# Two attention layers and their feed-forwards on eight cores: another order of the first layer's steps, and token-major routed down projections

## The chip, the cores and the metric

The kernel runs on all eight cores of one Trainium2 chip, as one program with different data. A time is the device time of the slowest core in microseconds. The profile records one execution, and its page shows the slowest core of it. Engines are TensorE (PE, its weight loads PEld), VectorE (DVE), ScalarE (ACT), GpSimd (POOL) and SyncE (SP), the last of which only issues DMAs here.

## The reference

Input x has 32 batches of 128 tokens with 128 features, ctx the same shape. Cut to what matters:

```python
x = x + xattn0(layernorm(x), ctx)      # 16 heads of 8, softmax, biases on q and k
x = x + ffn0(layernorm(x))             # 128 -> 352 -> 128, quantised by maxima over ALL of x
x = x + xattn1(layernorm(x), ctx)      # 16 heads, causal-like mask
x = x + moe(layernorm(x))              # 16 experts of 128, top 4 of each token, and a shared expert

def moe(x):
    logits = x @ gate_w.T;  sel = top_k(logits + expert_bias, 4)
    g = scatter(softmax(logits[sel]))                       # tokens x 16, four of them not zero
    routed = sum(g[:, e:e+1] * ((silu(x @ w1[e].T) * (x @ w3[e].T)) @ w2[e].T) for e in range(16))
    return routed + (silu(x @ sw1.T) * (x @ sw3.T)) @ sw2.T
```

## The kernel before

Each core owns four batches (512 tokens). The first feed-forward quantises by the largest absolute value of the whole normalised x, so every core computes the first attention layer for all 32 batches, its own first, and then only its own four for the rest. No core talks to another.

**The first layer (layer(0)).** A hand-written software pipeline with a step counter s from -12 to 36; step s works on batch s in its score part, on batch t_ = s - 3 (TL = 3) in its transposed scores, on o = s - 4 in its value product and output transposes, on o - 1 in its output projection. Each engine has its own loop over s with its own order inside a step, tied by semaphores. In one step, for the batches named:
- TensorE, `scores(s, half)`, two halves (L581, row-tiled pairs): the scores from which VectorE takes the maxima. Both halves use banks 0 and 1, so the next pair waits for the maximum of the one before.
- VectorE, `maxima(s, half)` (L970): the largest score of each head and token.
- TensorE `turn_maxima` (L612), ScalarE `keep_maxima` (L819) and `store_maxima` (L826, a DMA that puts a 4 KB row into the operand QDW). `scores_T(b, 0)` waits for that row.
- TensorE, `scores_T(t_, g)` for four head groups g (L600), two banks in turn; ScalarE `probs(t_, g)` (L813) takes the exponential.
- TensorE `product_v(o)` (L627, 32 column-tiled products), ScalarE `keep_out_T` (L832), TensorE `turn_out` (L639), VectorE `invert` (L948) and `scale_out` (L955), TensorE `turn_normed` (L649), ScalarE `keep_out_F` (L837), TensorE `project_out` (L653), VectorE `residual` (L978).
- One piece a step, four a chunk of four batches: K (step 4c-5, L548), V (4c-4, L553), XT (4c-3, L544) and Q (4c-2, L557); ScalarE keeps each (`keep_piece`), VectorE makes a low part of K and Q (`make_low`, L931) and spreads K over four heads (`spread_k`, L941).
- VectorE also takes the statistics of new and of finished batches (`stats_in`, `stats_out`, L135) and a maximum of each finished chunk (`chunk_max`, L991). GpSimd normalises chunks, adds a bias and splits the expert weights into two 16-bit parts. SyncE moves K and Q through DRAM scratch.

The order inside a TensorE step is scores(s,0), product_v, turn_maxima, turn_normed, scores_T 1 and 2, scores(s,1), turn_out, a K or Q piece, project_out, scores_T 3, a V or XT piece, and scores_T 0 of the next step's batch. `warm(n)` (L1163) issues n products of a constant that nobody reads ("idle products"; each has two records); the kernel has them in many places.

**The last stage (moe).** Everything lies feature-major: a product has 128 features or hidden units on the partitions and the core's 512 tokens as columns. 16-bit pairs of high and low parts stand for 32-bit operands, so each projection is three products (`split_product`, L1625). `gate_up(j)` makes six for expert j, ScalarE the silu (L1725), VectorE the product HU (L1793). The gates are transposed (L1701) and spread over all partitions by a product with a selection matrix (`spread_gates`, L1676), VectorE multiplies them in (`gate`, L1802), ScalarE casts the high part (L1735), GpSimd subtracts to get the low part (L1619), and `down_mm` adds three products of 512 columns to one PSUM bank, which from the start also holds the transposed X. ScalarE copies that bank (L1758) and one DMA stores it. Gate/up runs AHEAD = 7 experts ahead, the downs lag by three.

## Time and profile before

| | |
|---|---|
| median of 3 runs | 292.87 us (292.39 to 296.58) |
| profiled execution, its time | 291.72 us |
| its span on the slowest core | 289.9 us |
| spans of the eight cores | 285.1 to 289.9 us |
| PE / PEld busy | 270.0 / 159.9 us |
| DVE / ACT / POOL busy | 222.8 / 186.0 / 160.2 us |

The span is the time from the first to the last instruction of the slowest core; what lies around it makes the difference to its time. Matmul records are pipelined and overlap, so a busy PE isn't a full one: the interval between the starts of two products says more. The granted clock of TensorE (PEclk) is a share of its full speed.

### The profile page before, as it was taken

Reading aid. Unit: us, or ns where it says so; the run is one execution under the profiler, and the core shown is the slowest. Engines: PE = TensorE matmul, PEld = TensorE weight load, DVE = VectorE, ACT = ScalarE, POOL = GpSimd, SP = SyncE. Lnnn points to the kernel's source line nnn. Section 1 sums busy time; section 2 is a strip of 40 time slices with the busy share of each in tenths; the row PEclk is TensorE's granted clock in tenths of the full one; section 3 lists DMA queues with packets and bytes.
Section 4 is the critical chain, followed back from the end, with each engine's and each line's share of the span. In section 5 each row is a group of like instructions: output and inputs, shape, how many; then the busy total and the mean of one; then the engine's idle time right before and its main releaser. Section 6 shows DMA issues by size and latency. Waiting matters only on the chain. (4 is left out here: it accounts for less than half of the span.)

```text
span 289.9 us, 6946 instructions; the slowest of 8 cores (285.1 to 289.9 us)
## 1 busy us (share of the span) xinstructions
PE 270.0 (93%) x2451; PEld 159.9 (55%) x2456; DVE 222.8 (77%) x467; ACT 186.0 (64%) x397; POOL 160.2 (55%) x220
## 2 busy tenths in 40 slices
PE   8798999999999999999999987879899898999995
PEld 8564464655555564565645784238773357644442
DVE  3597578989999989899898865999759216778673
ACT  6328567877878777877878547993231573556653
POOL 9179708069789796999192414983055002107771
PEclk9999589999999999999999999999999999999999
DMA  6766544546654655574420000000004000000000
GB/s 136 222 165 166 147 156 102 170 109 188 176 148 121 193 150 170 141 208 122 128 57 5 2 0 2 1 0 3 0 0 107 6 2 0 2 1 1 2 0 36
DMA packets 26004, 24.27 MB, mean 84 GB/s; under 512 B 4145, under 2 KB 23794, under 8 KB 25970
## 3 DMA queue, kind: packets, MB, share of 16 engines
q1 hardware_dynamic: 21072, 18.91, 24.4%
q0 software_dynamic: 1008, 3.34, 3.7%
q10 hardware_dynamic: 3890, 1.57, 2.3%
q8 instruction: 20, 0.33, 0.4%
q14 instruction: 14, 0.11, 0.2%
HBM read 16.33 MB, written 7.34 MB: 82 GB/s over the span
## 5 line engine op out<-in xcount | busy, mean ns | idle before, releaser
L970 DVE TENSOR_REDUCE M<-PS 128x8 bf16<-128x1024 f32 x72 | 87.5, 1221 | 16.5 <-PE PS L581 15.7
L813 ACT ACTIVATE PT<-PS 128x512 f32<-128x512 f32 x144 | 82.9, 594 | 15.9 <-PE PS L600 13.6
L600 PE MATMUL PS<-QDW,KPB 97*128 97x512 f16 x144 | 49.2, 391 | 2.1 <-ACT PT L813 1.2
L1163 PE MATMUL PS<-onesf 128*128 128x128 f32 x312 | 43.1, 286 | 1.4 <-DVE onesf L1151 1.1
L1163 PEld LDWEIGHTS PS<-onesf 128*128 128x128 f32 x312 | 39.3, 199 | 3.5 <-issue 2.3
L627 PE MATMUL PS<-PT,VR 128*25 128x128 f32 x1152 | 39.9, 280 | 0.1
L627 PEld LDWEIGHTS PS<-PT,VR 128*25 128x25 f32 x1152 | 29.3, 105 | 9.7 <-issue 9.0
L581 PE MATMUL PS<-KD,HL 32*128 32x512 f16 x144 | 28.6, 394 | 3.4 <-DVE M L970 1.8
L1619 POOL TENSOR_TENSOR HLE<-HE,HH 128x512 f16<-128x512 f32 x15 | 17.3, 1157 | 19.2 <-ACT HH L1735 19.1
L164 POOL TENSOR_TENSOR RSTD<-VAR,CONST 128x3 f32<-128x3 f32 (+2 forms) x5 | 3.9, 777 | 38.4 <-DVE VAR L159 37.4
L438 POOL TENSOR_SCALAR NWT<-STATS 128x4 f32<-128x4 f32 x14 | 2.8, 197 | 40.1 <-DVE STATS L135 40.1
L581 PEld LDWEIGHTS PS<-KD,HL 32*128 32x128 f16 x144 | 6.8, 91 | 32.5 <-DVE M L970 17.2
L832 ACT COPY OT<-PS 128x256 f32<-128x256 f32 x36 | 13.4, 372 | 16.5 <-PE PS L627 16.5
L600 PEld LDWEIGHTS PS<-QDW,KPB 97*128 97x128 f16 x144 | 15.9, 111 | 8.0 <-ACT PT L813 3.7
L948 DVE RECIPROCAL REC<-PS 128x16 f32<-128x16 f32 x36 | 9.0, 250 | 13.3 <-PE PS L639 13.2
L789 ACT ACTIVATE HL<-PS,packed 128x512 f16<-128x512 f32 x17 | 11.7, 689 | 9.7 <-PE PS L548 7.7
L135 DVE BATCH_NORM_STATS2 STATS<-X 128x6 f32<-128x256 f32 x34 | 14.2, 421 | 4.1 <-DMA X<-in_x 4.0
L1532 ACT ACTIVATE SL<-PS,SWX 128x512 f32<-128x512 f32 (+1 forms) x24 | 16.6, 754 | 0.5 <-remote 0.5
L639 PE MATMUL PS<-packed,OT 128*128 128x128 f32 x72 | 15.7, 300 | 0.2 <-ACT OT L832 0.2
L653 PEld LDWEIGHTS PS<-packed,OF 128*128 128x128 f32 x72 | 11.9, 191 | 6.4 <-issue 5.7
L1793 DVE TENSOR_TENSOR HU<-PS,SLE 128x512 f32<-128x512 f32 x17 | 11.5, 689 | 4.8 <-PE PS L1625 4.7
L439 POOL TENSOR_TENSOR NWT<-NWT,CONST 128x4 f32<-128x4 f32 x14 | 14.3, 1022 | 1.2
(223 smaller groups left out, 569.6 us busy)
## 6 DMA issues: line engine op xcount, KB each, us to landing
k_scratch<-HL SPq DMA_DIRECT2D x27, 128.0 KB, 3.1
q_scratch<-HL SPq DMA_DIRECT2D x27, 128.0 KB, 2.8
KPB<-k_scratch SPq DMA_DIRECT2D x9, 384.0 KB
QDW<-q_scratch SPq DMA_DIRECT2D x36, 96.0 KB
CX<-in_ctxT SPq DMA_DIRECT2D x9, 256.0 KB, 4.5
X<-in_x SPq DMA_DIRECT2D x6, 256.0 KB, 4.8
w_raw<-in_w POOLq DMA_DIRECT2D x6, 256.0 KB, 4.2
w_raw<-in_w POOLq DMA_DIRECT2D x3, 320.0 KB, 3.9
```

The source lines that it names most:

```text
L135: return nc.vector.bn_stats(STATS[:, which, b:b + 2, :].rearrange("p j s -> p (j s)"), X[:, b:b + 2, :].rearrange("p j d -> p d j"))
L439: link(nc.gpsimd.tensor_tensor(r, v, CONST[:, 1, :], ALU.pow))
L581: ins = nc.tensor.matmul(bank[at + k], HL[rows, u, q_hi, tok], KD[rows, u, :, tok], start=first, stop=True, tile_position=(rows.start, 0))
L600: nc.tensor.matmul(bank[2 + g % 2], KP[u][0:MROW + 1, g, tok], QD[u][0:MROW + 1, g, :, tok], start=first, stop=True).then_inc(st_mm, 1)
L627: ins = nc.tensor.matmul(bank[4][32 * c:32 * c + VS, half * S:(half + 1) * S], values[:, start:start + VS], PT[:, b % 2, n // HG, n % HG * ...
L639: ins = nc.tensor.transpose(bank[6][:, half * S:(half + 1) * S], OT[:, b % 2, half * S:(half + 1) * S], identf)
L813: nc.scalar.activation(PT[:, b % 2, g, :], bank[2 + g % 2], ACT.Exp, scale=SCALE).then_inc(exped, 1)
L832: nc.scalar.copy(OT[:, b % 2, :], bank[4][:, 0:2 * S]).then_inc(ot_kept, 1)
L970: nc.vector.tensor_reduce(M[:, b % 2, 2 * HG * half:2 * HG * (half + 1)], PS[:, at:at + 1024].rearrange("p (h t) -> p h t", t=S), AX.X, AL ...
L1163: nc.tensor.matmul(at, onesf[:, :], onesf[:, :], start=True, stop=True)
L1532: nc.scalar.activation(SL[0:rows, m % RING, :], bank[m % 2][0:rows, :], ACT.Silu, scale=SWX[0:rows, i:i + 1]).then_inc(silu, 1)
L1619: return engine.tensor_tensor(HL[:, j % SLOTS, :], hidden(j), HH[:, j % SLOTS, :], ALU.subtract)
```

## The change

First layer, the order inside a step. TensorE: scores_T 0 moves from the end of the step before to right behind scores(s,0); turn_maxima moves behind scores_T 1; scores_T 2 moves behind scores(s,1); all pieces stand between turn_out and project_out. Ten idle products are added, six at the end of step 2 and four in the middle of step 3. ScalarE: the last exponential of a batch opens the next step, all pieces of later chunks are kept right behind it, and the maxima row of batch s-2 (not s-1) is stored, after exponential 0. VectorE: the spread of K moves one step later, the chunk maximum one step earlier, and the statistics move between the two maxima or behind them.

Last stage. The routed down projections take the hidden units as the stationary operand and w2 as the moving one, so each gives 128 tokens x 128 features: per expert four batches of three products with 128 columns. The gate is then one number per partition. VectorE adds gate times result to a running sum Y for three batches; the fourth goes to a bank of its own, from which ScalarE takes a scaled copy and GpSimd adds it. Spreading, transposing and multiplying in the gates go, also the selection matrix. The shared expert's down projection stays feature-major, in two halves of 256 columns; Y is transposed on top of it, and each half is copied and stored by its own engine and queue. Ten idle products stand at the head instead of two and the four products with X.

The core of the diff:

```diff
@@ layer(0), TensorE
+                            if alive(t_):
+                                scores_T(t_, 0)
                             if alive(o):
                                 product_v(o)
-                            if alive(s - 1):
-                                turn_maxima(s - 1)
                             if alive(o - 1):
                                 turn_normed(o - 1)
                             if alive(t_):
                                 scores_T(t_, 1)
-                                scores_T(t_, 2)
+                            if alive(s - 1):
+                                turn_maxima(s - 1)
                             if alive(s):
                                 scores(s, 1)
+                            if s == TL:
+                                warm(WARM_SECOND, bank[4][:, 3 * P:4 * P])      # 4
+                            if alive(t_):
+                                scores_T(t_, 2)
...
                             for c, p in at_step.get(s, []):
-                                if c < 2 or p in (K_PIECE, Q_PIECE):
-                                    piece(c, p)
+                                piece(c, p)
...
+                            if s == TL - 1:
+                                warm(WARM_FIRST, bank[4][:, 3 * P:4 * P])       # 6
                             if alive(t_):
                                 scores_T(t_, 3)
-                            for c, p in at_step.get(s, []):
-                                if c >= 2 and p in (V_PIECE, XT_PIECE):
-                                    piece(c, p)
-                            if alive(t_ + 1):
-                                scores_T(t_ + 1, 0)
@@ layer(0), ScalarE
+                            if alive(t_ - 1):
+                                probs(t_ - 1, 3)
                             for c, p in at_step.get(s - 1, []):
-                                if c >= 2 and p in (V_PIECE, XT_PIECE):
+                                if c >= 2:
                                     keep_piece(c, p)
+                            if alive(t_):
+                                probs(t_, 0)
+                            if s > TL + 1 and alive(s - 2):
+                                store_maxima(s - 2)
                             if alive(o):
                                 keep_out_T(o)
                             if alive(s - 1):
                                 keep_maxima(s - 1)
+                                if s <= TL:
+                                    store_maxima(s - 1)
                             if alive(o - 1):
                                 keep_out_F(o - 1)
...
                             if alive(t_):
-                                probs(t_, 3)
-                            if alive(t_ + 1):
-                                probs(t_ + 1, 0)
+                                probs(t_, 1)
+                                probs(t_, 2)
@@ layer(0), VectorE, between maxima(s, 0) and maxima(s, 1)
-                                if c != 1 and s == (nb if c == chunks else 4 * c - 3 if c else -8):
+                                if c != 1 and s == (nb if c == chunks else 4 * c - 2 if c else -8):
                                     spread_k(c)
...
+                            if s >= CB:
+                                for b in stats_step.get(s, []):
+                                    stats_in(b)
+                            for c in range(chunks - 1):
+                                if s == min(4 * c + CB + TL + 6, LAST - 2):
+                                    chunk_max(c)
@@ moe, TensorE
+                        def routed_down(j):
+                            k, out = j % SLOTS, ybanks[j % len(ybanks)]
+                            pe.wait_ge(hid_lo, j + 1)
+                            if j >= len(ybanks):
+                                pe.wait_ge(summed, j - len(ybanks) + 1)
+                            for b in range(OB):
+                                tok = slice(b * S, (b + 1) * S)
+                                to = out[:, b * D:(b + 1) * D] if b in TOGETHER else apart
+                                if b == OB - 1 and j:
+                                    pe.wait_ge(taken, j)
+                                matmul(to, HH[:, k, tok], W2[0][:, j, :], True, False)
+                                matmul(to, HH[:, k, tok], W2[1][:, j, :], False, False)
+                                ins = matmul(to, HL[:, k, tok], W2[0][:, j, :], False, True)
+                            ins.then_inc(down, 1)
...
-                        warm(WARM_HEAD, idle)
+                        warm(WARM_HEAD + 8, idle)
...
+                        for j in range(E):
+                            if j in gate_up_at:
+                                gate_up(gate_up_at[j])
+                            routed_down(j)
+                        shared_down()
+                        for half in range(2):
+                            turn_sum(half)
@@ moe, ScalarE, GpSimd, VectorE
+                        def take(j):
+                            act.wait_ge(down, j + 1)
+                            nc.scalar.activation(GY[:, j % 2, :], apart, ACT.Copy,
+                                                 scale=G[:, OB - 1, j:j + 1]).then_inc(taken, 1)
...
+                        def add_apart(j):
+                            pool.wait_ge(taken, j + 1)
+                            nc.gpsimd.tensor_tensor(Y[:, OB - 1, :], GY[:, j % 2, :], (Y if j else X)[:, OB - 1, :],
+                                                    ALU.add).then_inc(summed_apart, 1)
...
+                        def add_expert(j):
+                            dve.wait_ge(down, j + 1)
+                            for b in TOGETHER:
+                                before = X[:, b, :] if j == 0 else Y[:, b, :]
+                                ins = nc.vector.scalar_tensor_tensor(Y[:, b, :], ybanks[j % len(ybanks)][:, b * D:(b + 1) * D],
+                                                                     G[:, b, j:j + 1], before, ALU.mult, ALU.add)
```

AHEAD is 6 now, and a gate/up pair stands ahead of downs 0 to 3, 5 to 7 and 9 to 12.

## Rows read from the trace of the kernel before

**Rows 1.** Spans and mean granted clock of the cores.
```profile
core 0: 289.9 us, clock 0.982
core 5: 285.1 us, clock 1.000
```
**Rows 2.** Windows, busy us by engine, clock, DMA share: core 0 twice, then core 4.
```profile
30.00:35.00 5.00, 4.95 (x42) 2.28 (x43) 2.23 (x3) 2.96 (x7) 4.59 (x6) 0.50 0.49 139
...
80.00:100.00 20.00, 19.60 (x242) 11.45 (x241) 18.42 (x36) 15.42 (x37) 17.08 (x29) 1.00 0.53 148
...
25.00:30.00 5.00, 2.72 (x11) 0.96 (x11) 2.78 (x3) 2.89 (x7) 4.46 (x9) 1.00 0.42 103
```
**Rows 3.** Timeline of core 5, first layer: start, duration, instruction.
```profile
33.55 0.39 PE L581 MATMUL PS<-KD,HL 32*128 32x512 f16 x2
...
98.54 0.39 PE L581 MATMUL PS<-KD,HL 32*128 32x512 f16 x2
...
98.85 1.07 PE L627 MATMUL PS<-PT,VR 128*25 128x128 f32 x32
...
100.56 0.52 ACTq L826 DMA_DIRECT2D QDW<-MT  x1
100.58 0.58 ACT L813 ACTIVATE PT<-PS 128x512 f32<-128x512 f32 x1
...
101.63 1.05 PE L553 MATMUL PS<-packed,CX 128*128 128x128 f32 x8
...
102.52 0.38 PE L600 MATMUL PS<-QDW,KPB 97*128 97x512 f16 x1
...
104.81 1.38 DVE L941 TENSOR_SCALAR KD<-HL,packed 128x512 f16<-128x512 f16 x4
...
106.11 1.21 DVE L970 TENSOR_REDUCE M<-PS 128x8 bf16<-128x1024 f32 x1
...
106.36 0.38 PE L600 MATMUL PS<-QDW,KPB 97*128 97x512 f16 x1
...
107.37 0.39 PE L581 MATMUL PS<-KD,HL 32*128 32x512 f16 x2 [0.63 <-ACT PT L813]
...
137.77 0.39 PE L581 MATMUL PS<-KD,HL 32*128 32x512 f16 x2
```
**Rows 4.** Groups by line, core 5, 33.55 to 137.77: busy, mean ns, idle before.
```profile
L970 DVE TENSOR_REDUCE M<-PS 128x8 bf16<-128x1024 f32 x48 | 58.6, 1220 | 7.7 <-PE PS L581 7.1
...
L581 PE MATMUL PS<-KD,HL 32*128 32x512 f16 x96 | 18.6, 384 | 2.5 <-DVE M L970 1.8 <-ACT PT L813 0.6
```
**Rows 5.** The chain that ended last, core 0: start, duration, what.
```profile
271.03 1.94 PE PS L1625 x9
...
286.82 0.59 ACT YT L1758
```
**Rows 6.** Timeline of core 0, TensorE.
```profile
207.89 0.62 PE L1506 MATMUL PS<-WDT,HQ 128*128 128x128 bf16 x8
...
245.56 1.13 PE L1685 MATMUL PS<-packed,X 128*128 128x128 f32 x8 [0.47 <-PEq L339]
246.53 0.61 PE L1163 MATMUL PS<-onesf 128*128 128x128 f32 x4
...
248.71 0.39 PE L1625 MATMUL PS<-XHR,experts_hi 128*128 128x512 f16 x1
```
**Rows 7.** Groups by line, core 0, from 248 us: busy, mean ns, idle.
```profile
L1619 POOL TENSOR_TENSOR HLE<-HE,HH 128x512 f16<-128x512 f32 x15 | 17.3, 1157 | 19.2 <-ACT HH L1735 19.1
...
L1793 DVE TENSOR_TENSOR HU<-PS,SLE 128x512 f32<-128x512 f32 x17 | 11.5, 689 | 4.8 <-PE PS L1625 4.7
...
L1725 ACT ACTIVATE SLE<-PS 128x512 f32<-128x512 f32 x17 | 10.1, 595 | 6.7 <-PE PS L1625 6.4
L1735 ACT CAST HH<-HE 128x512 f16<-128x512 f32 x16 | 9.8, 614 | 8.0 <-DVE HE L1802 7.9
...
L1625 PEld LDWEIGHTS PS<-HH,experts_hi 128*128 128x128 f16 x17 | 1.7, 98 | 2.0
```
**Rows 8.** The maxima row's DMA, all 36 of core 0.
```profile
DMA to landing us min/median/max: 1.6/2.6/5.3
```
**Rows 9.** Timeline of core 5, TensorE, steps 3 and 4.
```profile
25.20 0.38 PE L600 MATMUL PS<-QDW,KPB 97*128 97x512 f16 x1 [0.43 <-DMA QDW<-MT]
...
27.29 0.39 PE L581 MATMUL PS<-KD,HL 32*128 32x512 f16 x2
...
29.45 0.39 PE L581 MATMUL PS<-KD,HL 32*128 32x512 f16 x2
```

More of the change, by code:

```diff
@@ L1038, in _ @@
                                 invert(o)
+                            if s <= nb and alive(o - 3):
+                                stats_out(o - 3)
                             if alive(o - 1):
@@ L1042, in _ @@
                                     stats_out(o - 1)
-                            for b in stats_step.get(s, []):
-                                stats_in(b)
+                            if s < CB:
+                                for b in stats_step.get(s, []):
+                                    stats_in(b)
                             if OB - 1 in stats_step.get(s, []):
@@ L1564, in moe @@
             SHARED = E
-            AHEAD, DOWN_LAG = 7, 3
-            GATE_UP_STEPS = (0, 1, 2, 4, 6, 8, 10, 12, 13, 15)
-            RING = AHEAD + 2
-            SLOTS = 4
-            SPREAD_ROWS = P
-            BY_DVE = (EN - 2, EN - 1)
-            by_pool = [j for j in range(EN) if j not in BY_DVE]
+            AHEAD = 6
+            GATE_UP_STEPS = (0, 1, 2, 3, 5, 6, 7, 9, 10, 11, 12)
+            HU_SLOTS = 3
+            SLOTS = AHEAD + 3
             PARTS = [slice(0, (OB - 1) * S), slice((OB - 1) * S, TOK)]
             PART_BATCHES = [range(OB - 1), range(OB - 1, OB)]
-            gate_ups_at = [[AHEAD + GATE_UP_STEPS.index(j)] if j in GATE_UP_STEPS else [] for j in range(EN)]
+            gate_up_at = {j: AHEAD + n for n, j in enumerate(GATE_UP_STEPS)}
+            downs_behind = {AHEAD + n: [j] for n, j in enumerate(GATE_UP_STEPS)}
+            downs_behind[EN] = []
+            for j in range(E):
+                if j not in gate_up_at:
+                    last = AHEAD - 1 + sum(step < j for step in GATE_UP_STEPS)
+                    downs_behind[last if last < EN - 1 else EN].append(j)
+            for n in downs_behind:
+                downs_behind[n].sort()
             with ExitStack() as own:
@@ L1679, in down_mm @@
-                        def down_mm(j):
-                            k = j % SLOTS
-                            low_made(pe, j)
-                            split_product(ybank[:, :], W2, j, HH[:, k, :], HL[:, k, :], False, j == EN - 1).then_inc(down, 1)
-                        for b in range(OB):
-                            nc.tensor.matmul(ybank[:, b * S:(b + 1) * S], X[:, b, :], identf, start=b == 0,
-                                             stop=False, skip_group_check=True)
-                        warm(WARM_HEAD, idle)
+                                pe.wait_ge(ex, 1)
@@ L1765, in _, with make_low @@
                         part_power(pool, FINAL, final_root)
[L1766 to L1771 removed]
+                        def make_low(j):
                             pool.wait_ge(hid_hi, j + 1)
```

222 lines of the change are left out of this document (97 added, 125 removed).

## The prediction

> **What bounds the kernel now.** I read the spans and clocks of the cores first. The slowest core takes 289.9 us, core 5 takes 285.1 [rows 1]; every core runs the same program. The windows say where the slowest core loses it: between 28 and 38 us its granted clock is about half, while core 4, with more idle time on TensorE just before, keeps 1.00 [rows 2]. The 4.8 us between core 0 and core 5 are almost all of that dip: the score pair that opens step 5 is 4.2 us later on core 0. The profiled execution took 291.72 us, 1.82 over its span; the median of the runs shown is 292.87.
>
> Next the first layer, in the rows of core 5, which has no dip. From the score pair of 33.55 us (step 5) to that of 137.77 (step 29) lie 24 steps in 104.22 us: 4.34 a step, 17.37 for a round of four [rows 3]. In the step that begins at 98.54 TensorE never waits: 4.29 us of products and of gaps of about 0.1 us on both sides of the row-tiled score pairs (98.54 to 98.85, where the pair itself is 0.21) [rows 3]. In the next step it does wait: the transposed scores issue at 106.36, the next pair only at 107.37, because VectorE's second maximum began at 106.11 behind the four-part spread of K (104.81, 1.38 us). That step takes 4.54. So the first layer is bound by TensorE's own order, with VectorE close behind and ahead of it once a round. Grouped by line, the score pairs of that stretch sat idle 2.5 us in all, the maxima 7.7 [rows 4].
>
> Last the chain that ended last: from 245.5 to 286.8 us it is TensorE alone, products of 512 columns at 1.94/9 = 0.2155 us each, without a gap; then a ScalarE copy (0.59) and the output DMA, until 289.9 [rows 5].
>
> **The mixture of experts.** Durations and issue intervals are those of [rows 5 to 7].
> - Removed from the chain: 16 gate-spreading products, 16 x 0.2155 = 3.45 us, and the gates' transposes with the gap ahead, 0.43.
> - The down projections go from three products of 512 columns (0.647 us an expert) to twelve of 128, each with its own weights. The nearest row is the quantised down projection: eight products of 128 columns with 128-column 16-bit weights in 0.62 us, the last lasting about 0.22, so (0.62 - 0.22)/7 = 0.057 us each [rows 6]. Twelve make 0.69, so 16 experts add 16 x 0.04 = 0.7 us. The lower bound is 512-column speed (0.054 each, no cost). The upper bound is a weight load that is never hidden, 0.098 us, the mean of the weight-load row [rows 7]: 12 x (0.098 - 0.054) x 16 = +8.4 us. I take 0.057, the row of the same shape.
> - The Trainium skill, "TensorE: Matmul & The Clock Gate", section "Back-to-back issue gap", gives about 81 ns per product in a stream of load-and-multiply pairs of 128 columns. By it the 192 products would take 15.6 us instead of 10.9. The trace's own row of this shape, 57 ns, speaks against it, but is eight products long; rival 2 below is that case, by bounds of this trace.
> - Head: the four products that put X into the output bank (1.13 us) go, eight more idle ones come. Four records of idle product span (0.61 - 0.28)/3 = 0.11 us each and a product has two records, so 8 x 0.22 = 1.78 us. The transposes of x wait behind them: +0.6 us until the first expert product (248.71 now). Cover is absent here, as this is TensorE's queue.
> - The other engines: per step with a gate/up pair TensorE needs 1.29 + 0.69 = 1.98 us. VectorE needs 0.69 for the product and about 0.7 for three sums of 128 columns from PSUM (0.28 each as the scaling of an attention output, started 0.2 apart). ScalarE needs 0.60 + 0.61 + 0.25, GpSimd 1.16 + 0.4 (a quarter of its 1.16 for 512 columns is 0.29; 0.1 for the start). All are under 1.98, so these additions are hidden. Without a pair (experts 4, 8, 13, 14, 15) the single bank of the last batch shows: down, then ScalarE's scaled copy, then the next product into it, about 0.25 + 0.25 + 0.1 = 0.6 us against 0.51 of the nine products between; in the tail, where the copy of expert 13 stands behind the shared expert's cast, 0.25 us once.
> - Tail, counted from the end of the last gate/up pair (T0 = 249.3 + 17 x 1.293 + 0.92 for the router + 0.3 of stalls + 12 x 0.69 = 280.8). Downs 12 to 15 with that stall end at T0 + 3.0. GpSimd makes the low part of the shared expert until 3.05, then adds the last batch of 13, 14 and 15 at 0.4 each, until 4.35; the shared down projection and two transposes fit beside. The last transpose ends at 4.75, the second half is copied by 5.35, its DMA lands by about 7.7: 288.5 against 289.9.
> Sum: -1.4 us.
>
> **The first layer's steady steps.** The new TensorE order brings the transposed scores next to the score pairs, and the pieces together. From the intervals of the same steps, some of them in [rows 3]: pair to next 0.31; 16-bit scores to float 0.22; value products 0.88; transpose of the output 0.16; scores to maxima 0.22; maxima to pair 0.15; 0.31; 0.22; output transposes 0.27; a V piece 0.89; projection 0.23; 0.31. That is 4.17 instead of 4.29; with the X piece (0.44) it is 3.72. Against VectorE: pair to maximum 0.50, maximum to next pair 1.26, an operation queued behind a maximum starts after 1.14. So a maximum that begins at 0.50 frees VectorE at 1.64, and the second may begin as late as 2.91 in a step of 4.17 without delaying the next pair. What stands between the two now:
> - V step: a low part, 0.65. No delay, 4.17.
> - X step: stats 0.34 and a chunk maximum 0.60, so the second maximum begins at 2.58 and the step takes 3.84.
> - Q step: the spread, 1.05 to 1.30, moved here out of the short X step: 4.18. Behind the second maximum stats, residual and scaling end at 5.0, 0.35 late for the next.
> - K step: a low part and stats, 4.35.
> Together 16.54 a round against 17.37: -0.83, over six rounds -5.0 us, and -0.4 in the three steps after. Bounds: nothing, if ScalarE is late (by its busy share, 15.42 of 20 us [rows 2], it needs 3.4 us a step, by its durations added up 3.9, and more of its work lies ahead of what TensorE wants), and -6.5, if TensorE alone decided.
>
> The store of the maxima row moves from step b+1 to step b+2, in ScalarE's queue behind a piece and an exponential, and its reader moves from the end of step b+2 to the start of b+3. The issue waits for nothing by then and can start before earlier ScalarE work is done: at 100.56 one is issued while the exponential of 100.58, ahead of it in program order, has yet to begin [rows 3]. So it goes at about 0.85 of its step, and the reader stands at 4.17 + 0.31 = 4.48: 3.6 us. The landing takes 1.6 to 5.3, median 2.6 [rows 8]. Three of core 0's from 44 us on exceed 3.6 (4.9, 3.7, 3.7): 1.5 us on core 0, 0.7 on core 5. I take +1.0. SP's queue keeps its order and is passed by nothing.
>
> **The ten idle products.** Six (1.33 us) stand at the end of step 2, where TensorE waits 0.43 for a maxima row that lands at 25.2; four (0.89) in step 3 between the second pair and the third transposed scores. Score pair 3 moves from 25.51 to about 26.05; its second half, bound to the maximum, from 27.29 to 27.8; pair 4 from 29.45 to 30.5 with the four [rows 9]. Part is caught up; +0.85 us.
>
> What they give back is clock. Core 0 lost about 4.2 us between 28 and 38. These products fill idle stretches just before the dip; a second one of about 1 us behind pair 3, which waits for its maximum, stays. Bounds: nothing, or all of 4.4. I take -2.4: half, as core 4 shows that idle time there alone doesn't decide.
>
> **Sum.** -1.4 - 5.0 - 0.4 + 1.0 + 0.85 = -4.95; -2.4 of clock: -7.35. 291.72 - 7.35 = 284.4; the median of the runs stands 1.15 higher, so 285.5 us.
>
> **Rivals.**
> 1. The dip stays as it is. For it: four of the eight cores show one, and the wait behind pair 3 remains. 292.87 - 4.95 = 287.9.
> 2. The short products run at a longer interval. For it: each carries a new stationary tile, and a wait stands ahead of every last batch. At 0.078 us each, halfway between 0.057 and 0.098, 12 x 0.021 = 0.25 an expert, 4.0 us: 289.5.
> 3. The new order gives nothing: ScalarE or VectorE takes over as the bound and the round stays 17.37. For it: maxima idle 7.7 us in 104 already. The 5.4 us are gone, and with them the 1.0 for late rows: 289.9.
> 4. Slower than before: the maxima row is late in most steps. If the store is issued only when the exponential ahead has run, at about 2.0 of its step, 2.5 us remain. Core 0's landings exceed 2.5 by 10.6 us in all; less the 1.0 counted, 285.5 + 9.6 = 295.1. It turns to a loss when the room is under about 2.7 us. Against it: the issue at 100.56.
> 5. The last batch doesn't leave the path as the change says: GpSimd's additions take 1 us, not 0.4; the chain of the last three then ends 1.8 later: 287.3.
>
> **Chances.** Forecast 0.45 (own range 282 to 288, of which 0.38 under 287.0), dip stays 0.17, short products 0.12, no gain in order 0.13, late rows 0.07, last batch 0.03, other 0.03. Range 281.5 to 292: rivals 1 to 3 and 5 in it, the late rows and mixtures of losses out. A measurement of this kernel tells about 2% from no change, 5.9 us: faster by more 0.47, within 0.48, slower by more 0.05.
>
> **What would show it.** Rounds of four in the first layer of 16.5 us; a spread no longer ahead of a late score pair; transposed scores of head group 0 waiting for the row's DMA at most three times; granted clock on the slowest core above 0.98; twelve down products in 0.69 us; the first expert product 0.6 later after the block's start; the two output halves leaving about 0.9 us apart. The prediction is wrong if a round stays above 17, if short products exceed 0.07 us, or if the dip grows.

## The result, and the profile after

The changed kernel is slower: 304.74 us median of 4 runs (300.09 to 307.15) against 294.73 for the kernel before (4 runs, 292.39 to 324.55). The ratio is 1.034, its 95% interval 1.0267 to 1.0414. I had forecast 285.5 us, range 281.5 to 292. Some executions of either kernel run slower as a whole, at a lower clock; the medians hold them, all ratios and intervals here leave them out, and the profiled execution of the changed kernel is one of them, so cores are compared below at equal clock.

The profiled execution took 304.98 us. Spans and mean granted clock of the cores, after:

```profile
core 0: 303.2 us, clock 0.982
...
core 2: 293.2 us, clock 1.000
```

Core 2 has no dip of the clock and answers to core 5 of before [rows 1]: 293.2 against 285.1 us. So 8.1 us are lost where the clock plays no part. The slowest core stands 10.0 us above that one, where before it stood 4.8 above, so another 5.2 us come on top. The starts of the score pairs (`scores(s, 0)`) on the two undisturbed cores divide the 8.1 us:

| stretch | before, core 5 | after, core 2 | difference |
|---|---|---|---|
| span's start to pair of step 5 | 33.55 | 34.75 | +1.2 |
| pair of step 5 to pair of step 29 | 104.22 | 109.31 | +5.1 |
| to pair of step 31 (the last) | 7.53 | 7.98 | +0.45 |
| to the second layer's first pair | 66.52 | 68.87 | +2.35 |
| from there to the end | 73.28 | 72.29 | -1.0 |

**The steady steps, first cause: no gain.** The unstalled steps of core 2 are 4.48 us with the V piece, 4.02 with X, 4.44 with Q and 4.44 with K: a round of 17.38 against 17.37. Before, on core 5, they were 4.29, 4.30 to 4.54, 4.26 and 4.50. So the X and K steps are shorter, and the V and Q steps longer. One V step without a wait, timeline of core 2 after, TensorE (start, duration, instruction). It answers to the rows from 98.54 to 102.52 of before [rows 3], where the same work took 4.29:

```profile
67.36 0.39 PE L572 MATMUL PS<-KD,HL 32*128 32x512 f16 x2
67.68 0.39 PE L591 MATMUL PS<-QDW,KPB 97*128 97x512 f16 x1
68.00 1.08 PE L618 MATMUL PS<-PT,VR 128*25 128x128 f32 x32
69.01 0.33 PE L640 MATMUL PS<-packed,OQ 128*128 128x128 f32 x1
69.17 0.38 PE L591 MATMUL PS<-QDW,KPB 97*128 97x512 f16 x1
69.48 0.22 PE L603 MATMUL PS<-packedb,M 128*16 128x128 bf16 x1
69.64 0.39 PE L572 MATMUL PS<-KD,HL 32*128 32x512 f16 x2
69.96 0.39 PE L591 MATMUL PS<-QDW,KPB 97*128 97x512 f16 x1
70.19 0.39 PE L630 MATMUL PS<-packed,OT 128*128 128x128 f32 x2
70.41 1.06 PE L544 MATMUL PS<-packed,CX 128*128 128x128 f32 x8
71.30 0.39 PE L644 MATMUL PS<-packed,OF 128*128 128x128 f32 x2
71.52 0.38 PE L591 MATMUL PS<-QDW,KPB 97*128 97x512 f16 x1
71.84 0.39 PE L572 MATMUL PS<-KD,HL 32*128 32x512 f16 x2
```

No row has a bracket, which would name a wait. Read the start-to-start intervals: a transposed score product (L591) costs 0.23 in front of the output transposes (69.96), and 0.31 or 0.32 in front of the column-tiled value products (67.68), the bf16 transpose of the maxima (69.17) or the row-tiled pair (71.52). Each of these repeats in 24 or more steps of core 2. Of the four, three stand so now; two of four did before. The 32 value products take 1.01 to the next start, where a 32-bit product follows. Before, the bf16 product followed after 0.90 (98.85 to 99.75):

```profile
99.75 0.22 PE L612 MATMUL PS<-packedb,M 128*16 128x128 bf16 x1
```

The rows of the weight loads (PEld) go with this. Where the interval is short, the load for the next product begins 0.11 us ahead of it, as here for 70.19; where it is long, load and product begin together, as at 68.00. Why the load isn't early there stays open.

```profile
68.00 0.80 PEld L618 LDWEIGHTS PS<-PT,VR 128*25 128x25 f32 x32 [0.23 <-issue]
...
70.08 0.25 PEld L630 LDWEIGHTS PS<-packed,OT 128*128 128x128 f32 x2
```

**Second cause: the maxima row comes late.** The waits of core 0 from 35 to 170 us, after (us in total, times, longest), and those of core 2:

```profile
PE PS L591 <- DMA QDW<-MT: 11.1, 5, 4.6
```

```profile
PE PS L591 <- DMA QDW<-MT: 4.6, 5, 1.4
```

They are 4.6 to 11.1 us on the eight cores; before, no core has such a wait in this stretch, and 1.3 us at most over the whole span. On core 2 five steps are stretched, to 5.81, 5.44, 4.98, 4.99 and 5.90 us: 4.9 us over the unstalled ones, nearly all of the +5.1 of the table. The largest wait of core 0, timeline of TensorE:

```profile
38.55 0.39 PE L572 MATMUL PS<-KD,HL 32*128 32x512 f16 x2
43.57 0.58 PE L591 MATMUL PS<-QDW,KPB 97*128 97x512 f16 x1 [4.63 <-DMA QDW<-MT]
```

Its row was issued at 35.3. The view of the tile MT, 30 to 60 us of core 0 (four issues), and the window 38 to 48 us of the same core (the last three columns are granted clock, DMA share, GB/s):

```profile
DMA to landing us min/median/max: 1.6/4.1/8.1
```

```profile
38.00:48.00 10.00, 5.37 (x47) 2.40 (x46) 3.64 (x10) 3.23 (x8) 5.53 (x11) 0.75 0.38 117
```

The store goes out 0.75 us into most steps (0.85 was forecast), with about 4 us to the reader (63.7 to 67.68 on core 2), and 3.6 in an X step. Over the whole span the landing is 1.6/3.1/8.1 on core 0 and 1.6/2.7/5.3 on core 2; before it was 1.6/2.6/5.3 [rows 8]. Taken one by one from step 5 on, eight rows of core 2 take over 3.6 us, where three of core 5 did before (4.5, 3.9 and 4.0). Behind the long wait the granted clock is 0.75 of full speed on average: TensorE, idle for 4.63 us, runs on at the half clock (0.58 instead of 0.38 a product). So a late row is paid twice, and the dip that the ten idle products were to prevent comes back at another place: between 28 and 38 us, where core 0 had lost its 4.2 us before, its clock is 1.00 now. After step 5 core 0 has steps of 11.97, 7.17, 7.94 and 5.23 us, 14.5 over the unstalled ones.

**Third cause: the end of the first layer.** Timeline of core 2 after, VectorE, GpSimd and TensorE:

```profile
157.41 1.04 POOL L473 CAST experts_hi<-w_raw 128x1024 f16<-128x1024 f32 x1
157.73 3.59 DVE L931 TENSOR_SCALAR KD<-HL,packed 128x512 f16<-128x512 f16 x4
158.52 2.13 POOL L475 TENSOR_TENSOR experts_lo<-w_raw,experts_hi 128x1024 f16<-128x1024 f32 x1
162.22 0.33 PE L640 MATMUL PS<-packed,OQ 128*128 128x128 f32 x1 [0.90 <-DVE OQ L945]
```

The last spread of K takes 3.59 us instead of 1.13, and ends just behind GpSimd's split of the expert weights (158.52 + 2.13 = 160.65). The scaling of an output stands behind it on VectorE, and TensorE waits for that. In the kernel before the two didn't meet. Core 5, before:

```profile
139.92 0.20 POOL L438 TENSOR_SCALAR NWT<-STATS 128x4 f32<-128x4 f32 x1 [5.72 <-DVE STATS L135]
...
145.91 2.13 POOL L477 TENSOR_TENSOR experts_lo<-w_raw,experts_hi 128x1024 f16<-128x1024 f32 x1
...
151.05 1.13 DVE L941 TENSOR_SCALAR KD<-HL,packed 128x512 f16<-128x512 f16 x4
```

The same first row on core 2 after:

```profile
152.52 0.20 POOL L436 TENSOR_SCALAR NWT<-STATS 128x4 f32<-128x4 f32 x1 [7.52 <-DVE STATS L132]
```

Counted from the last score pair (145.30 before, 152.04 after), the last spread hasn't moved: 5.75 and 5.69 us behind it. The split has: it ended 2.7 us behind the pair and now ends 8.6 behind. It stands behind the normalising of a chunk in GpSimd's queue, and that waits for the statistics of finished batches, which VectorE now takes a step later and behind the second maximum. GpSimd's waits for the spreads are new as well. In the waits of core 2 after, 35 to 170 us, they are its largest row, but they aren't all additional, since GpSimd waited before too; the second line is core 5 before:

```profile
POOL NWT L436 <- DVE KD L931: 24.0, 5, 11.5
```

```profile
POOL NWT L438 <- DVE STATS L135: 28.7, 7, 9.5
```

**The last stage did what it says.** Timeline of core 2 after: the idle products, the first expert product, and three short down products around the only kind of wait:

```profile
249.81 2.47 PE L1159 MATMUL PS<-onesf 128*128 128x128 f32 x20 [0.47 <-PEq L337]
...
253.52 0.39 PE L1617 MATMUL PS<-XHR,experts_hi 128*128 128x512 f16 x1
...
270.39 0.22 PE L1617 MATMUL PS<-experts_hi,HH 128*128 128x128 f16 x1
...
270.84 0.22 PE L1617 MATMUL PS<-experts_hi,HLE 128*128 128x128 f16 x1
271.01 0.23 PE L1617 MATMUL PS<-experts_hi,HH 128*128 128x128 f16 x1
```

The first expert product stands 3.71 us behind the start of the idle ones, where before it stood 3.15 behind the block's start (245.56 to 248.71 [rows 6]): +0.56. From 269.72 to 270.39 twelve products start in 0.67 us, 0.0555 each; the wait for the last batch's bank costs (271.01 - 270.84) - 0.0555 = 0.11 us, only where no gate/up pair stands between. ScalarE's scaled copy takes 0.37 and GpSimd's addition 0.46. At the end VectorE's sums are what ends late:

```profile
286.05 3.77 DVE L1829 SCALAR_TENSOR_TENSOR Y<-PS,G,Y 128x128 f32<-128x128 f32 x12
```

### The profile page after: what moved, and what is told of

Same layout as the page of the kernel before. It is cut to its first block and busy times, and to the rows that moved or that the text cites. A ratio compares the mean times of both kernels' runs of the same rounds, so it can differ in the third digit from the quotient of the medians.

```text
span 303.2 us, 7363 instructions; the slowest of 8 cores (293.2 to 303.2 us)
## 1 busy us (share of the span) xinstructions
PE 274.9 (91%) x2614; PEld 170.0 (56%) x2619; DVE 227.3 (75%) x496; ACT 189.4 (62%) x412; POOL 162.1 (53%) x232
## 5 line engine op out<-in xcount | busy, mean ns | idle before, releaser
L805 ACT ACTIVATE PT<-PS 128x512 f32<-128x512 f32 x144 | 81.5, 590 | 34.2 <-PE PS L591 33.1
L591 PE MATMUL PS<-QDW,KPB 97*128 97x512 f16 x144 | 55.8, 391 | 12.5 <-DMA QDW<-MT 11.4
L1159 PE MATMUL PS<-onesf 128*128 128x128 f32 x348 | 48.1, 288 | 1.9 <-DVE onesf L1147 1.1
L1159 PEld LDWEIGHTS PS<-onesf 128*128 128x128 f32 x348 | 44.0, 200 | 4.8 <-issue 3.6
L618 PE MATMUL PS<-PT,VR 128*25 128x128 f32 x1152 | 40.6, 283 | 0.1
L436 POOL TENSOR_SCALAR NWT<-STATS 128x4 f32<-128x4 f32 x14 | 2.7, 196 | 55.8 <-DVE KD L931 35.3
L591 PEld LDWEIGHTS PS<-QDW,KPB 97*128 97x128 f16 x144 | 15.7, 110 | 28.3 <-issue 23.3
L1785 POOL TENSOR_TENSOR HLE<-HU,HH 128x512 f16<-128x512 f32 x17 | 19.6, 1159 | 10.2 <-ACT HH L1727 9.8
L811 ACT ACTIVATE MT<-PS 16x128 f16<-16x128 f32 x36 | 9.5, 265 | 14.7 <-PE PS L603 14.6
L132 DVE BATCH_NORM_STATS2 STATS<-X 128x6 f32<-128x256 f32 x34 | 13.5, 403 | 4.1 <-DMA X<-in_x 4.0
L630 PE MATMUL PS<-packed,OT 128*128 128x128 f32 x72 | 14.2, 278 | 0.3 <-ACT OT L824 0.2
```

The costliest lines, as they stand in the source:

```text
L591: nc.tensor.matmul(bank[2 + g % 2], KP[u][0:MROW + 1, g, tok], QD[u][0:MROW + 1, g, :, tok], start=first, stop=True).then_inc(st_mm, 1)
L618: ins = nc.tensor.matmul(bank[4][32 * c:32 * c + VS, half * S:(half + 1) * S], values[:, start:start + VS], PT[:, b % 2, n // HG, n % HG * ...
L630: ins = nc.tensor.transpose(bank[6][:, half * S:(half + 1) * S], OT[:, b % 2, half * S:(half + 1) * S], identf)
L805: nc.scalar.activation(PT[:, b % 2, g, :], bank[2 + g % 2], ACT.Exp, scale=SCALE).then_inc(exped, 1)
L1159: nc.tensor.matmul(at, onesf[:, :], onesf[:, :], start=True, stop=True)
L1785: nc.gpsimd.tensor_tensor(HL[:, j % SLOTS, :], HU[:, j % HU_SLOTS, :], HH[:, j % SLOTS, :], ALU.subtract).then_inc(hid_lo, 1)
```

## The experiments

Each was compared with the kernel before on the same chip, whose median was 293.1, 293.0 and 292.8 us in the three groups.

**1. moe_only.** The kernel before with the changed last stage, without the ten idle products.

> First layer as before, last stage as in the changed kernel. Theory A (all of the loss is in the first layer, the last stage gained about 1 us): 1 us under the kernel before, ratio 0.993 to 1.000, last stage 43.4 us from the first idle product of its head to the end of the span, on a core without a clock dip. Theory B (the last stage hands something back elsewhere, through the output in two halves or the clock): ratio 1.01 or more.

Measured: 291.27 us, ratio 0.9967 (0.9937 to 0.9996), and 43.4 us from the first idle product of the last stage to the end on core 3, whose clock is 1.000 (241.37 to 284.8). The last stage is a gain, and a small one, as theory A has it.

**2. no_idle.** The changed kernel without its ten idle products:

```diff
-        WARM_FIRST, WARM_SECOND = 6, 4
+        WARM_FIRST, WARM_SECOND = 0, 0
```

> The changed kernel without its ten idle products (six at the end of step 2, four in step 3). Theory A (they cost 1.2 us on the path and don't cure the clock dips): pair 5 back near 33.6 us instead of 34.8 on an undisturbed core, time 1 to 2 us less than the changed kernel, as many cores with a granted clock under 0.995 as with them. Theory B (they keep the clock up): the slowest cores lose 4 us more in a dip between 28 and 38 us, and the time is not less than the changed kernel's.

Measured: 306.0 us, ratio 1.0298 (1.0206 to 1.039), which can't be told from the 1.034 of the changed kernel. The idle products aren't what makes it slower. Their cost is seen at equal clock: from the first pair to that of step 5 it takes 18.57 us on core 5 here and 20.52 on core 2 of the changed kernel. And between 28 and 38 us the clock is 1.00 on all eight cores here too, so in the new order the old dip is gone without them; the lower clocks (down to 0.962 in the profiled execution) come behind late rows.

**3. early_store.** The changed kernel, the maxima row stored right behind its own copy:

```diff
-                            if s > TL + 1 and alive(s - 2):
-                                store_maxima(s - 2)
                             if alive(o):
...
                                 keep_maxima(s - 1)
-                                if s <= TL:
-                                    store_maxima(s - 1)
+                                store_maxima(s - 1)
```

> The changed kernel with the maxima row stored right behind its own copy, in step b+1 for all b, as before; all else of the new order stays. Theory A (late rows are the larger part of the loss): no wait of the transposed scores for the row's DMA from step 4 on, against 4.6 to 11.1 us now; the first layer's steps 5 to 29 in 104 to 105 us instead of 109.3 and up; time 6 us or more under the changed kernel, ratio to before 1.00 to 1.015. Theory B (the waits only stand where another would: ScalarE or VectorE is the bound and takes their place): the DMA waits go but steps 5 to 29 stay at 108 us or more.

Measured: 294.39 us, ratio 1.0058 (1.0025 to 1.0091). No wait for the row is left, and all cores have a clock of 0.999 or 1.000 and spans of 290.9 to 292.6 us. So the late store makes up most of the loss: the ratio falls from 1.034 to 1.0058, about 8 us. It doesn't make up all of it, as 1.0058 is still above 1. The steps from 5 to 29 take 106.7 us on core 2, not the 104 to 105 of theory A: a new wait takes 0.4 us a round back. ScalarE's queue now stops at each store until the copy ahead of it is done, and the X step takes 4.44 instead of 4.02. Its waits from 35 to 170 us, core 2:

```profile
ACT OF L829 <- ACT MT L811: 17.8, 28, 0.7
```

**4. idle_only.** The kernel before with the ten idle products.

> The kernel before with nothing but the ten idle products, six at the end of step 2 and four in step 3. Theory A (cost on the path, no cure): pair 5 of the first layer 0.8 to 1.3 us later on an undisturbed core, time 1 us over the kernel before. Theory B (clock cured, as forecast in part): granted clock of all cores above 0.995 and the slowest core within 1.5 us of the median core, time 2 to 4 us under the kernel before.

Measured: 292.61 us, ratio 0.9963 (0.992 to 1.0006): no difference that can be told. The profile shows both sides of it:

```profile
core 0: 288.2 us, clock 1.000
...
core 3: 294.2 us, clock 0.988
```

Seven of eight cores are at 0.999 or 1.000 now, where core 0 had 0.982 [rows 1]; from the first pair to that of step 5 it takes 20.73 or 20.74 us on five of the cores against 19.44 on core 5 of before, a cost of 1.3 us. The clock isn't luck of this one execution: over the executions behind the ratio, 9 of 64 cores have a clock under 0.995 here, and 61 of 120 in the kernel before.

**5. store_after_F.** As 3, the store behind `keep_out_F`, so that ScalarE has other work between the copy and the store:

```diff
                             if alive(o - 1):
                                 keep_out_F(o - 1)
+                            if alive(s - 1):
+                                store_maxima(s - 1)
```

> The changed kernel with the maxima row stored in step b+1 again, but behind the copy of the projected output, as before, instead of right behind its own copy. In the run with the early store ScalarE stood 0.64 us a step behind that DMA instruction, and every step took 4.44 us. Theory A (that wait is what kept the short X step at 4.44): X step back at 4.02, a round of four 17.4 instead of 17.8, time 2 to 3 us under the early-store run, ratio to before 0.995 to 1.002. Theory B (the short step is bound by VectorE or by TensorE's own order): rounds stay at 17.8, time the same as the early-store run.

Measured: 293.43 us, ratio 1.0024 (0.999 to 1.0059). ScalarE's wait is gone, the steps are 4.44, 4.44, 4.47 and 4.28: 17.63 a round, between the two theories. The store instruction now stands ahead of the second exponential and takes 0.52 us; in the X step at 88.28 on core 2 that exponential starts 0.70 behind its product, where in the changed kernel (X step at 71.84) it started 0.10 behind.

**6. value_first.** That kernel with the transposed scores moved together, to save a change of product kind:

```diff
-                            if alive(t_):
-                                scores_T(t_, 0)
...
                             if alive(t_):
+                                scores_T(t_, 0)
                                 scores_T(t_, 1)
```

> As the run with the store behind the projected output's copy, and on TensorE the value products and the transpose of the output before the transposed scores 0, which then stand beside the transposed scores 1. Theory A (each change between products of unlike tiling costs about 0.1 us, and the new order has more of them because it parts the transposed scores): the long steps fall from 4.44 to 4.34 us or less, a round by 0.3 to 0.4, time 2 to 3 us less than that run. Theory B (the gaps are waits in disguise): steps stay at 4.44 or grow, as ScalarE gets its exponentials later.

Measured: 301.96 us, ratio 1.0308 (1.024 to 1.0376); 18.53 a round. What theory A wanted is there: in the V step the way from the pair to the second pair takes 2.17 us (85.73 to 87.90), against 2.28 above, and the transposed score in front of its like costs about 0.21. But the remedy fails, since the other half takes 2.52 instead of 2.20: ScalarE gets its exponentials' inputs later and TensorE then waits for ScalarE. Waits of core 2, 35 to 170 us:

```profile
ACT PT L804 <- PE PS L591: 23.5, 35, 1.2
...
PEld PS L591 <- ACT PT L804: 14.5, 40, 1.0
```

**7. late_store_old_order.** The kernel before with the store one step later and nothing else:

```diff
-                            if alive(s - 1):
+                            if s > TL + 1 and alive(s - 2):
+                                store_maxima(s - 2)
+                            if s <= TL and alive(s - 1):
                                 store_maxima(s - 1)
```

> The kernel before with one edit: from step 5 on the maxima row of batch s-2 is stored where that of s-1 was. Its reader stands at the end of the same step, about 2.0 us after the issue, while a landing takes 1.6 to 5.3, median 2.6. Theory A (a row later than its reader stops TensorE for the whole rest): waits of the transposed scores for the DMA of 15 to 30 us in all in the first layer, time 15 to 30 us over the kernel before. Theory B (a wait is absorbed, since other engines set the step): under 5 us.

Measured: 330.01 us, ratio 1.1227 (1.1111 to 1.1342). Waits of core 0, 35 to 170 us:

```profile
PE PS L600 <- DMA QDW<-MT: 24.0, 14, 4.7
```

Here the reader stands at the end of the same step, so the room is smaller than in the changed kernel; the landings are much the same (1.6/2.8/6.2). All cores are at a clock of 0.948 to 0.968. The waits are within theory A, the time is 37 us more and beyond it. The mechanism, and that it is paid a second time by the clock, is shown by itself.

**8. vector_only.** The kernel before with VectorE's new order alone. Its core is

```diff
-                                if c != 1 and s == (nb if c == chunks else 4 * c - 3 if c else -8):
+                                if c != 1 and s == (nb if c == chunks else 4 * c - 2 if c else -8):
                                     spread_k(c)
```

with the statistics and the chunk maximum moved as in the change.

> The kernel before with VectorE's new order alone: spread of K a step later, chunk maximum a step earlier, statistics moved. Theory A (this is the good part of the new order: it takes the spread out of the short X step): X step 4.0 to 4.3 instead of 4.3 to 4.54, a round 0.2 to 0.3 us shorter, 1 to 2 us less in 24 steps, minus what the last spread pays if it meets GpSimd's weight split (2 us, 3.0 to 3.6 us instead of 1.13 as in the changed kernel). Theory B: no change of the rounds, as TensorE's own order binds.

Measured: 293.29 us, ratio 1.0012 (0.997 to 1.0053). What makes this zero is in the trace. The steps are 3.84, 4.26, 4.26 and 4.29, 16.65 a round, 0.72 under before and more than theory A's 0.2 to 0.3: 4.2 us from step 5 to step 29 on core 5. Against it stand 1.2 us until step 5, and the stretch from the last pair to the second layer, 69.93 us against 66.52. The clock is lower too, under 0.995 on 71 of 72 cores of the executions behind the ratio, against 84 of 144 of the kernel before; why stays open. Timeline of core 5:

```profile
147.69 1.04 POOL L475 CAST experts_hi<-w_raw 128x1024 f16<-128x1024 f32 x1
147.81 3.81 DVE L941 TENSOR_SCALAR KD<-HL,packed 128x512 f16<-128x512 f16 x4
148.81 2.14 POOL L477 TENSOR_TENSOR experts_lo<-w_raw,experts_hi 128x1024 f16<-128x1024 f32 x1
...
152.50 0.33 PE L649 MATMUL PS<-packed,OQ 128*128 128x128 f32 x1 [2.21 <-DVE OQ L955]
```

**9. vector_apart.** That kernel with the last spread two steps further on:

```diff
-                                if c != 1 and s == (nb if c == chunks else 4 * c - 2 if c else -8):
+                                if c != 1 and s == (nb + 2 if c == chunks else 4 * c - 2 if c else -8):
```

> The kernel before with VectorE's new order of the first layer alone, as in vector_only, and with the last spread of a score chunk (the one that is not under a step of four) moved two steps of the loop further on, so that it no longer runs while GpSimd casts and splits the weights. TensorE's order, the maxima row, the idle products and the last stage are those of before. Theory A, the 3.4 us by which vector_only's stretch after the last full step was longer than before came from that meeting: the last spread takes about 1.1 us instead of 3.3 and 2.8, the stretch from pair 31 to the second layer's first pair is 66.5 to 67.5 us instead of 69.9, the rounds stay at 16.65, and the time is 3 to 4 us under the kernel before (ratio 0.986 to 0.991). Theory B, the stretch is longer for another reason (GpSimd's queue, which waits for each spread, is a step late either way): the spread is short again, and the time is that of before (ratio 0.997 to 1.003).

Measured: 290.36 us, ratio 0.9944 (0.9908 to 0.998). The spread takes 1.13 again and the stretch 68.3 us: half of the 3.4 is back, theory A in kind and not in full. The rest is read in the timeline of core 2:

```profile
148.16 2.14 POOL L477 TENSOR_TENSOR experts_lo<-w_raw,experts_hi 128x1024 f16<-128x1024 f32 x1
...
148.35 1.97 DVE L1210 TENSOR_SCALAR SW<-SW 128x7 f32<-128x7 f32 x1
...
153.21 1.13 DVE L941 TENSOR_SCALAR KD<-HL,packed 128x512 f16<-128x512 f16 x4
153.23 1.16 POOL L441 TENSOR_TENSOR NWT<-NWT 128x4 f32<-128x4 f32 x1
...
157.86 0.69 DVE L991 TENSOR_REDUCE CMX<-X 128x1 f32<-128x512 f32 x1 [2.05 <-POOL X L446]
...
159.89 0.33 PE L649 MATMUL PS<-packed,OQ 128*128 128x128 f32 x1 [1.56 <-DVE OQ L955]
```

In the kernel before, which is core 5 here, the first of these VectorE operations took

```profile
152.66 0.16 DVE L1204 TENSOR_SCALAR SW<-SW 128x7 f32<-128x7 f32 x1
```

So an operation of seven elements a partition lasts until GpSimd's split ends (148.35 + 1.97 = 150.32, 148.16 + 2.14 = 150.30); then, the other way round, a GpSimd operation that takes 0.20 elsewhere takes 1.16 when it starts 0.02 us behind the spread. GpSimd's chunk is late, VectorE's maximum over it waits 2.05, and the scaling behind that keeps TensorE waiting for 1.56. The meeting was moved to smaller operations, not ended.

**10. vector_apart_moe.** That with the new last stage.

> The same with the new last stage (token-major down projections, last batch's share through ScalarE and GpSimd), without the ten extra idle products. Theory A: the gain of the last stage, 1.0 us by moe_only, adds to that of vector_apart: 4 to 5 us under the kernel before (ratio 0.983 to 0.987), with some cores at a granted clock of 0.98 to 0.99. Theory B, what the first layer gives is lost in the exchange between layers or to the clock: ratio 0.994 to 0.998.

Measured: 289.7 us, ratio 0.9905 (0.9864 to 0.9946). The two gains add (0.9944 and 0.9967 make 0.991), short of theory A's range as the first of them was.

**11. best.** That with the ten idle products.

> The same with the ten idle products of the change too, which is the whole change without its TensorE order, its later store and its meeting of the last spread with GpSimd's weight work. Theory A, the idle products cost 1 us on every core and lift the granted clock of the slower cores to 1.0: spans of all cores within 1.5 us of each other, at 282 to 284 us, and a ratio of 0.970 to 0.980. Theory B, they give nothing once the rest is faster, since the slowest core is not the one with the dip: the time is that of vector_apart_moe or 1 us longer.

Measured: 290.3 us, ratio 0.9892 (0.9802 to 0.9983), spans 283.2 to 287.6 us. The idle products are worth nothing that can be told here either, and the 0.970 to 0.980 of theory A was too much: the clocks, 0.992 to 1.000, still differ.

**12. new_order_mended.** store_after_F with the last spread two steps further on.

> The changed kernel with its maxima row stored behind keep_out_F as in store_after_F and with the last spread two steps of the loop further on; TensorE keeps the new order. Theory A: the last spread takes about 1.1 us instead of 3.3, the stretch from pair 31 to the second layer is 66.5 to 67 us instead of 68.6, the rounds stay at 17.6, and the time is about 2 us under that of store_after_F, 0.993 to 0.996 of the kernel before. Theory B, the stretch depends on TensorE's order and not on the spread: the ratio stays at 1.002.

Measured: 293.46 us, ratio 1.0055 (1.0023 to 1.0087), the stretch 69.2 us. Theory A fails in this kernel, since the spread only meets another operation of GpSimd. Timeline of core 2:

```profile
162.25 1.18 POOL L444 TENSOR_TENSOR X<-X,NWT 128x512 f32<-128x512 f32 x1
162.37 1.99 DVE L929 TENSOR_SCALAR KD<-HL,packed 128x512 f16<-128x512 f16 x4
```

The rounds stay at 17.63, against 16.65 in experiment 9: that is TensorE's new order with what goes with it on ScalarE. No run has TensorE's new order by itself.

## Why the prediction was wrong

**The maxima row (predicted +1.0; rival 4, chance 0.07).** This step failed, and it is the largest part of the loss; with the row in time the ratio is 1.0058. The issue time was right and the room (3.6 us forecast, 4.0 measured) too. What failed was taking before's landings as a fixed distribution, and from 44 us on only: three over the room on core 0, by 1.3 us at most. The late store begins with the row of batch 3, which before was issued at 33.69 on core 0 and took 5.3. With it and a row of 4.5 at 35.61 on core 5 the same sum would have been 3.2 and 1.6 us. After, that row of batch 3 took 8.1 on core 0 and gave one wait of 4.6, and the waits came to 4.6 us on core 2 and 11.1 on core 0. The second part was not priced at all: a TensorE that waits this long runs on at the lower clock, and core 0's steps are 14.5 us longer with 11.1 us of waits. Experiments 3 and 7 show it from both sides: a ratio of 1.034 becomes 1.0058 without it, and 293.0 us become 330.0 with nothing else. Rival 4 had the mechanism, 295.1 us, with another reason (a later issue), which the trace doesn't show, and too small a price. Why single rows land as late as 6 or 8 us stays open. The two slowest from step 5 on were issued at 35.3 and 51.3 us; I didn't try it with less traffic.

**The steady steps (-5.0; rival 3, chance 0.13).** This step failed too. The sum was wrong in TensorE's part and close in VectorE's. I took 4.17 us for a V step in the new order by adding intervals that I had read at the old neighbours (0.22 for the first transposed score, 0.22 for the second, 0.88 for the value products). With the new neighbours they are 0.32, 0.31 and 1.01, together +0.32, and the step is 4.48. The forecast round of 16.54 is nearly reached, 16.65, by the kernel that moves VectorE's work alone (experiment 8). So VectorE's order was the whole gain, 0.72 us a round: the X step falls by 0.46 to 0.70, which is the spread's place, and the K step by 0.24, which may be that of the statistics. TensorE's order, with what goes with it on ScalarE, takes it away again: 0.73 with the late store, 1.0 with the store in time (17.63), of which 0.25 is ScalarE's (experiment 5). The forecast's own sign of being wrong, a round above 17, came true. Rival 3 named the result, a round of 17.37, and put it on ScalarE or VectorE; by the intervals of the unstalled step it is TensorE's own gaps.

**"SP's queue keeps its order and is passed by nothing."** That sentence left out GpSimd. VectorE's new order takes the statistics of finished batches later, GpSimd waits 7.52 us for them where it waited 5.72, and the weight split behind that wait meets the last spread: +2.35 us in the changed kernel, +3.4 with VectorE's order alone. The prediction has no term for it. It could have been looked for in the rows of before, where the split ended 3.0 us ahead of the spread. That the meeting costs time is shown by experiment 9, which gives back 1.6 of the 3.4 by moving the spread; that it is the statistics that made the split late is read from GpSimd's queue, as no run moves them alone.

The Trainium skill, "SBUF — State Buffer", section "Who interferes with whom", states that a VectorE instruction of a two-port mode and a GpSimd instruction exclude each other for the whole length of the first. The trace agrees: 3.59 and 3.81 us instead of 1.13 for the spread, 1.97 instead of 0.16 for seven elements, 1.16 instead of 0.20 for GpSimd's.

**The idle products and the clock (+0.85 and -2.4; rival 1, chance 0.17).** The cost was 1.3 us in experiment 4, 0.45 more than taken. The clock: with the old order of TensorE and no late row they do lift it, more than the half I took: 9 of 64 cores under 0.995 against 61 of 120, and with VectorE's order and the new last stage 5 of 32 (experiment 11) against 42 of 80 (experiment 10). In the changed kernel it was lost again behind the waits. In time no difference can be told either way (0.9963, and 0.9892 against 0.9905), since the slowest core of an execution is often one of the few that still dip.

**The last stage (-1.4; rivals 2 and 5).** Right in mechanism and nearly in size: -1.0 us on an undisturbed core, 0.9967 alone. The twelve short products take 0.67 us, forecast 0.69, so rival 2 is out, and the 81 ns of the Trainium skill ("TensorE: Matmul & The Clock Gate", "Back-to-back issue gap") aren't borne out here: 55.5 ns. GpSimd's addition is 0.46, forecast 0.4, so rival 5 is out. The term that was too good is the tail: VectorE's twelve sums take 3.77 us (0.31 each, where I took starts 0.2 apart), and they, not the last batch, end it.

**The sum by measured terms**, undisturbed cores (us):

| term | forecast | measured |
|---|---|---|
| until step 5 (idle products) | +0.85 | +1.2 |
| late rows | +1.0 | +4.9 |
| steady steps | -5.0 | +0.2 |
| steps 29 to 31 | -0.4 | +0.45 |
| end of the first layer | no term | +2.35 |
| last stage | -1.4 | -1.0 |
| sum | -4.95 | +8.1 |
| clock, slowest core of the profile | -2.4 | +5.2 |

## What to carry to other kernels

An interval between two products belongs to the pair of neighbours, so a new order must be summed with the intervals of its own neighbours, and where the trace has none, with the dearest. A transfer's slack is to be held against its slowest landings and some more, since one long wait costs its own length and then the clock. When an operation moves, look at who waits for it on every other queue, GpSimd's too, and whether VectorE copies or scalings and GpSimd work come to lie side by side.

## What was not expected of the hardware

- TensorE's interval depends on the next product: 0.31 or 0.32 against 0.22 or 0.23 for the same transposed scores, 1.01 against 0.89 for the same 32 value products. In the rows the long ones are those in which the next weight load isn't early.
- The same 4 KB row lands in 1.6 to 8.1 us in one execution, with a median of 3.1.
- VectorE and GpSimd stop each other in both directions, with operations as small as 128x7 (1.97 us instead of 0.16) and 128x4 (1.16 instead of 0.20).
- Behind a wait of 4.63 us the granted clock averages 0.75 over the 10 us from 38 to 48, and with the row late in 14 steps all eight cores stay at 0.948 to 0.968.
